# A two-layer graph network on one core: the dense stage's turn in halves with constants in PSUM, and the second layer's sums scaled into a bank of their own

## The edit

In the dense stage TensorE turns a chunk in two halves through one PSUM bank of 512 columns where it used two banks, and ScalarE takes the halves with two Relu passes. The bank set free holds three constants or small sums of VectorE's passes: the batch-norm factor `bn_b`, the layer-norm factors of the rows that VectorE normalises, and the sums of `centre`. In the second layer ScalarE scales a finished bank into a PSUM bank of its own, `shown`, out of which VectorE adds; the seed of a later bank then waits for the scaling alone, and comes behind it in program order, and the scaling waits until VectorE has added the bank before. TensorE reads the registers of two batches at once and waits once for both.

```
-        NW_DIS, NW_SUM, NW_VAR, NW_STD, NW_OUT = range(5)
+        ps_turn, ps_const, ps_v = ps[:, 2048:2560], ps[:, 2560:3072], ps[:, 3072:4096]
+        bn_b, x1_sums = ps_const[:, 0:D], ps_const[:, D:D + ROWS]
+        FACTORS = (COPIED - EARLY) * DVE_ROWS
+        factors_c = ps_const[:, D + ROWS:D + ROWS + 2 * FACTORS].rearrange("p (i n) -> p i n", i=2)
+        HALF = ROWS * D // 2
...
-                def relu_turned(m):
-                    act.wait_ge(turned, m + 1)
+                def relu_turned(m, half):
+                    act.wait_ge(turned, 2 * m + half + 1)
                     if m >= 2:
                         act.wait_ge(v_psum, m - 1)
-                    act.activation(rT[m % 2], ps_turn, ACT.Relu).then_inc(rT_made, 1)
+                    act.activation(rT[m % 2][:, half * HALF:(half + 1) * HALF], ps_turn, ACT.Relu).then_inc(rT_made, 1)
...
                 for j in range(len(slots) + 5):
                     each(j - 2, gelu)
+                    each(j - 3, relu_first)
                     if chunk_in(j - 4) in root_after:
                         root(chunk_in(j - 4))
                     each(j - 3, square)
                     if EARLY <= j < CHUNKS:
                         rows(j)
-                    each(j - 3, relu_turned)
+                    each(j - 3, relu_second)
...
-                def turn(m):
+                def turn(m, half):
                     pe.wait_ge(centred, m + 1)
-                    if m:
-                        pe.wait_ge(rT_made, m)
-                    for j in range(ROWS // 2):
-                        last = pe.transpose(ps_turn[:, j * P:(j + 1) * P], hd_of(m)[:, j * P:(j + 1) * P], ident[:, :])
+                    if m or half:
+                        pe.wait_ge(rT_made, 2 * m + half)
+                    for j in range(ROWS // 4):
+                        at = half * HALF + j * P
+                        last = pe.transpose(ps_turn[:, j * P:(j + 1) * P], hd_of(m)[:, at:at + P], ident[:, :])
...
                 for j in range(len(slots) + 5):
-                    each(j - 3, turn)
+                    each(j - 3, turn_first)
                     each(j - 5, weigh)
+                    each(j - 3, turn_second)
                     each(j - 1, z_sum)
...
-                    scale, mean2 = (norm_x[:, i, m * ROWS:m * ROWS + DVE_ROWS] for i in range(2))
+                    scale, mean2 = (factor(i, m) for i in range(2))
...
-                        dve.tensor_tensor(t3(z[m % 2], D), rows, over_r(bn_b[:, :], ROWS), ALU.mult).then_inc(agg_in_z, 1)
+                        dve.tensor_tensor(t3(z[m % 2], D), rows, over_r(bn_b, ROWS), ALU.mult).then_inc(agg_in_z, 1)
...
-                    dve.reduce_sum(nw_of(NW_SUM, m), t3(xd_of(m), D), AX_X)
+                    dve.reduce_sum(x1_sums, t3(xd_of(m), D), AX_X)
...
-AHEAD = ACC - 1
+AHEAD = ACC
...
+        shown = ps[:, ACC * SLOT:ACC * SLOT + 512]
...
                 def seed(b):
                     act.wait_ge(seed_in[b % SEED_RING], 16 * (b // SEED_RING + 1))
                     if b >= ACC:
-                        act.wait_ge(added, act.value_load(done_tab[0:1, b - ACC:b - ACC + 1], min_val=1, max_val=TURNS))
+                        act.wait_ge(scaled, 1 + b - ACC + 1)
...
                 def scale(b):
-                    act.wait_ge(batches_done, act.value_load(done_tab[0:1, b:b + 1], min_val=1, max_val=TURNS)
-                                if b < BANKS - 1 else BATCHES + OH_RING)
+                    if b:
+                        turn_before = act.value_load(done_tab[0:1, b - 1:b], min_val=1, max_val=TURNS)
+                    if b < BANKS - 1:
+                        done = act.value_load(done_tab[0:1, b:b + 1], min_val=1, max_val=TURNS)
+                    else:
+                        done = BATCHES + OH_RING
+                    if b:
+                        act.wait_ge(added, turn_before)
+                    act.wait_ge(batches_done, done)
                     act.wait_ge(x1_in[b % XS_RING], 16 * (b // XS_RING + 1))
                     for t in range(TILES_BANK):
-                        at = bank_of(acc, b)[:, t, :]
                         n = (BANKS - 1 - b) * TILES_BANK + t
-                        last = act.activation(at, at, ACT.Identity, scale=dis_t[:, n:n + 1])
+                        last = act.activation(shown[:, t * D:(t + 1) * D], bank_of(acc, b)[:, t, :], ACT.Identity, scale=dis_t[:, n:n + 1])
...
                 for b in range(BANKS):
+                    scale(b)
                     if b + AHEAD < BANKS:
                         seed(b + AHEAD)
-                    scale(b)
...
                     for r in range(OH_RING):
-                        at = i * STEP_TAB + r * 2 * BATCH
-                        _, columns = nc.values_load_multi_w_load_instructions(
-                            step_tab[0:1, bass.ds(at, 2 * BATCH)], engines=[mybir.EngineType.PE],
-                            min_val=0, max_val=(ET - 1) * D, skip_runtime_bounds_check_because=clamped)
+                        if r % 2 == 0:
+                            _, pair = nc.values_load_multi_w_load_instructions(
+                                step_tab[0:1, bass.ds(i * STEP_TAB + r // 2 * PAIR_TAB, PAIR_TAB)],
+                                engines=[mybir.EngineType.PE], min_val=0, max_val=(ET - 1) * D,
+                                skip_runtime_bounds_check_because=clamped)
+                            wait_alone(pe, seeded, needs[r] & 127)
+                            wait_alone(pe, groups_in, needs[r + 1] & 127)
+                        columns = pair[r % 2 * 2 * BATCH:(r % 2 + 1) * 2 * BATCH]
...
-                        wait_alone(pe, seeded, needs[r] & 127)
-                        wait_alone(pe, groups_in, needs[OH_RING + r] & 127)
                         wait_alone(pe, hot_made, i * OH_RING + (r + 1))
...
-                        dve.tensor_tensor(row, t3(ps[:, bass.ds(at_bank, SLOT)], 2 * D)[:, :, 0:D], row, ALU.add)
+                        dve.tensor_tensor(row, t3(ps[:, bass.ds(at_bank, 512)], D), row, ALU.add)
```

More of the change, by code:

```diff
@@ L55 @@
 DVE_ROWS = 5
+COPIED = 43
 S_RING = 8
@@ L80 @@
 assert BANKS + 1 < 128 and MSG_GROUPS < 128
-STEP_TAB = OH_RING * (2 * BATCH + 2)
+PAIR_TAB = 2 * 2 * BATCH
+STEP_TAB = OH_RING // 2 * (PAIR_TAB + 2)
 TURN_TAB = 3
@@ L150, in build @@
         b2_b = sb("b2_b", [P, D])
-        bn_b = sb("bn_b", [P, D])
         b_rows = w_ea[0:1, 0:512]
@@ L172, in build @@
         sums_tmp = sb("sums_tmp", [P, 7, ROWS])
-        nw = sb("nw", [P, 5, S_RING, ROWS])
+        nw = sb("nw", [P, 4, S_RING, ROWS])
         vecs = sb("vecs", [1, 3, D])
@@ L476, in build, with factor @@
         z = [ps[:, 0:1024], ps[:, 1024:2048]]
-        ps_turn, ps_v = ps[:, 2048:3072], ps[:, 3072:4096]
-        NW_DIS, NW_SUM, NW_VAR, NW_STD, NW_OUT = range(5)
+        ps_turn, ps_const, ps_v = ps[:, 2048:2560], ps[:, 2560:3072], ps[:, 3072:4096]
[3 more added lines that the diff above has]
+        HALF = ROWS * D // 2
+        def factor(i, m):
+            if EARLY <= m < COPIED:
+                return factors_c[:, i, (m - EARLY) * DVE_ROWS:(m - EARLY + 1) * DVE_ROWS]
+            return norm_x[:, i, m * ROWS:m * ROWS + DVE_ROWS]
+        NW_DIS, NW_VAR, NW_STD, NW_OUT = range(4)
         root_after = [m for m in range(CHUNKS) if m % 2 or m == CHUNKS - 1]
@@ L691, in rows @@
                     if m >= H_RING:
-                        act.wait_ge(turned, m - H_RING + 1)
+                        act.wait_ge(turned, 2 * (m - H_RING) + 2)
                     for r in range(DVE_ROWS, ROWS):
@@ L723, in square, with relu_first, relu_second @@
                     act.activation(sq_d, hd_of(m), ACT.Square).then_inc(squared, 1)
-                def relu_turned(m):
-                    act.wait_ge(turned, m + 1)
+                def relu_turned(m, half):
+                    act.wait_ge(turned, 2 * m + half + 1)
                     if m >= 2:
                         act.wait_ge(v_psum, m - 1)
-                    act.activation(rT[m % 2], ps_turn, ACT.Relu).then_inc(rT_made, 1)
+                    act.activation(rT[m % 2][:, half * HALF:(half + 1) * HALF], ps_turn, ACT.Relu).then_inc(rT_made, 1)
+                def relu_first(m):
+                    relu_turned(m, 0)
+                def relu_second(m):
+                    relu_turned(m, 1)
                 for j in range(len(slots) + 5):
                     each(j - 2, gelu)
+                    each(j - 3, relu_first)
                     if chunk_in(j - 4) in root_after:
@@ L817, in _, with turn_first, turn_second @@
                 pe.wait_ge(vecs_copied, 1)
-                def turn(m):
+                def turn(m, half):
                     pe.wait_ge(centred, m + 1)
-                    if m:
-                        pe.wait_ge(rT_made, m)
-                    for j in range(ROWS // 2):
-                        last = pe.transpose(ps_turn[:, j * P:(j + 1) * P], hd_of(m)[:, j * P:(j + 1) * P], ident[:, :])
```

(53 more changed lines are left out.)

## What the kernel has to compute

```
h = relu(layernorm(x))
xl, xr, e = h @ W_l + b_l, h @ W_r + b_r, edge_attr @ W_e
alpha = softmax over the edges of one target of att . leaky_relu(xl[src] + xr[dst] + e)
out = segment_sum(xl[src] * alpha, dst) + bias
x = x + gelu(batchnorm(out) + h)
h = relu(layernorm(x))
dis = 1 / sqrt(1 + in-degree)
v = h @ W2
out = segment_sum(v[src] * dis[src] * dis[dst], dst) + v * dis * dis + b2
x = x + out
```

## Baseline

| | before |
|---|---|
| median of 3 runs | 2175.68 us |
| lowest, highest | 2162.03, 2181.32 us |
| time of the profiled execution | 2166.72 us |
| its span in the trace | 2164.9 us |
| granted TensorE clock, mean | 0.785 |
| busy: TensorE / VectorE / ScalarE / GpSimd | 1186.0 / 1543.7 / 1070.4 / 1561.9 us |
| edge stage | 0 to about 1080 us |
| dense stage | about 1080 to 1601 us |
| second layer | 1601.6 us to the end |

### One profiled run, no edit

The page is one execution under the profiler, slowest core; times in us unless marked ns, Lnnn a source line. Parts: engine busy times, 40 slices in busy tenths (PEclk is TensorE's granted clock), DMA queues, the critical chain, the costliest instruction groups (busy, mean ns, idle before and its releaser), DMA issues. The chain is left out here.

```text
span 2164.9 us, 32940 instructions
## 1 busy us (share of the span) xinstructions
PE 1186.0 (55%) x7045; PEld 875.5 (40%) x7046; DVE 1543.7 (71%) x4465; ACT 1070.4 (49%) x2783; POOL 1561.9 (72%) x1593
## 2 busy tenths in 40 slices
PE   0431724517172451716278888888855656666665
PEld 0220523405052340515144454455535555555564
DVE  6446767486776747676758898989856676777777
ACT  1442635426263542626248888888724444444431
POOL 5777777777777777777777777777737777777750
PEclk9765866759586675858568888888878899999999
DMA  6631333324133332312057888878658888887751
GB/s 96 93 99 25 110 78 97 89 56 126 30 108 78 97 89 56 101 25 70 26 170 221 247 250 250 250 237 256 206 135 187 185 195 182 186 185 173 170 118 24
DMA packets 446220, 290.92 MB, mean 134 GB/s; under 512 B 363313, under 2 KB 389489, under 8 KB 446097
## 3 DMA queue, kind: packets, MB, share of 16 engines
q1 hardware_dynamic: 387831, 237.18, 40.3%
q0 software_dynamic: 50496, 52.34, 11.4%
q10 hardware_dynamic: 7770, 0.21, 1.1%
HBM read 172.86 MB, written 116.72 MB: 134 GB/s over the span
## 5 line engine op out<-in xcount | busy, mean ns | idle before, releaser
L603 POOL DMA_INDIRECT work<-in_x,idx_stage x784 | 770.4, 983 | 250.6 <-issue 238.3
L432 POOL DMA_INDIRECT agg<-rec,row_i x392 | 409.9, 1046 | 128.7 <-issue 119.3
L1314 POOL DMA_INDIRECT rec<-vt,edge_tab x392 | 369.8, 943 | 122.7 <-issue 108.5
L1394 PE MATMUL ps<-rec,work 128*128 x2368 | 336.6, 302 | 208.4 <-issue 93.6
L1394 PEld LDWEIGHTS ps<-rec,work 128*128 128x128 f32 x2368 | 308.9, 211 | 236.8 <-issue 236.8
L644 ACT ACTIVATE work<-work,small 128x64 f32<-128x64 f32 x784 | 265.8, 426 | 112.3 <-DVE small L878 112.3
L762 PE MATMUL ps<-ident,work 128*128 128x128 f32 x392 | 78.7, 362 | 428.9 <-ACT work L644 428.8
L762 PEld LDWEIGHTS ps<-ident,work 128*128 128x128 f32 x392 | 60.8, 186 | 439.4 <-ACT work L644 439.4
L1337 ACT ACTIVATE ps<-ps,rec 128x64 f32<-128x64 f32 x784 | 168.3, 302 | 125.6 <-PE ps L1394 124.3
L1425 DVE TENSOR_TENSOR work<-ps,norm_x 128x1024 f32<-128x1024 f32 x152 | 185.6, 1221 | 51.6 <-PE ps L1394 47.1
L695 ACT ACTIVATE work<-work,norm_x 128x64 f32<-128x64 f32 x539 | 183.1, 426 | 0.7 <-DVEq L1080 0.7
(11 more groups left out here) (230 smaller groups left out, 2166.6 us busy)
## 6 DMA issues: line engine op xcount, KB each, us to landing
work<-in_x SPq DMA_DIRECT2D x98, 512.0 KB, 4.5
agg<-work SPq DMA_DIRECT2D x49, 520.0 KB
work<-agg SPq DMA_DIRECT2D x49, 520.0 KB, 5.4
x1t<-work SPq DMA_DIRECT2D x49, 512.0 KB, 6.3
vt<-work SPq DMA_DIRECT2D x49, 512.0 KB
work<-vt SPq DMA_DIRECT2D x98, 256.0 KB
work<-x1t SPq DMA_DIRECT2D x98, 256.0 KB
out_x<-work SPq DMA_DIRECT2D x97, 256.0 KB, 3.1
```

The source lines that it names most:

```text
L432: pool.indirect_dma_start(agg, bass.IndirectOffsetOnAxis(ap=row_i[:, a:a + 1].bitcast(U32), axis=0), rec[:, a, 0:ROW], None, bounds_check= ...
L603: pool.indirect_dma_start(xg[s][:, a:a + D], None, x, bass.IndirectOffsetOnAxis(ap=idx_stage[s][:, i:i + 1].bitcast(U32), axis=0), bounds_ ...
L1314: pool.indirect_dma_start(msgs[:, i * D:(i + 1) * D], None, vt, bass.IndirectOffsetOnAxis(ap=src_e[:, i:i + 1].bitcast(U32), axis=0), boun ...
L1394: last = pe.matmul(acc[:, bass.ds(to[k], 2 * D)], onehot[:, r * OH + k * P:r * OH + (k + 1) * P], over_r(msgs[:, bass.ds(of[k], D)], 2), s ...
```

## On the chip

Run time went up by 1.5%.

The changed kernel takes 2202.94 us (median of 4 runs, 2196.01 to 2208.17) where the kernel before takes 2169.26 us in the same comparison: a ratio of 1.0148, with a 95% interval of 1.0086 to 1.021. It is slower by about 34 us, where a fall of 39 us was forecast.

What follows compares the result with a forecast made beforehand. The prediction took the second layer as bound by a ScalarE-VectorE ring and the dense stage by a nearly gapless VectorE. It summed 37 + 5 - 3 = 39 us off 2175.7 us, so 2137 us, range 2112 to 2163 us.

Steps and rivals of the forecast that it cites:

- 3 us lost: Dense stage: ScalarE's 1.00 us Relu becomes two 0.60 us passes, the first ahead of VectorE's squares; 3 us lost.
- The prediction's rival: Dense stage's first Relu delays squares, 29 us; second layer waits for TensorE, keeps 20 us: 2185 us; no own chance given.
- the ring between ScalarE and VectorE: Second layer: seed leaves the add, seed, scale, add cycle; each wait shrinks about 0.65 us, about 37 us gained.
- reading TensorE's registers for two batches at once: Batches: a third of TensorE's own 0.62 us gaps goes, counting mostly in the last 20 to 25 batches; 5 us gained.
- VectorE's wait for the scaling: Second layer: 57.3 us in 350 us, some 37 waits of 1.56 us, each to shrink to 0.9 us; 24 us gained.
- Reading constants out of PSUM: Dense stage: VectorE reading a constant from PSUM shortens no pass that the rows show.
- VectorE's wait for Gelu: Dense stage: VectorE's only large wait, 16.9 us in 400 us; otherwise nearly without a gap, so the stage hardly gains.

## Looking back

### Why the prediction was wrong

**The main cause.** The kernel became slower because the dense stage's first Relu pass waits for TensorE's product with W2, and was put ahead of the squares in ScalarE's program. ScalarE stood still 95.4 us for that product, VectorE 80.4 us for the squares, and the dense stage went from 499.6 to 577.4 us. With the squares moved ahead of that Relu, one line, the kernel took 2132.95 us instead of 2202.94 us; with a third buffer for the turned chunk, in the old order, so that the Relu hardly waits for the product, 2130.91 us. Either gives back about 70 us, nearly all that the dense stage had lost, and what is left is the second layer's gain on the kernel before (2171.26 us in that comparison).

**The step that failed.** The prediction said of the dense stage that one Relu pass becomes two, that "the first stands ahead of the squares that VectorE reduces", and put this at 3 us lost. It gave no working for the 3 us, and named the pass's own 0.60 us and not what the pass waits for. The wait on the product was in the code before, in the same words, but there the Relu stood last in ScalarE's round, some 5 to 6 us after Gelu, when the product was long done: the trace before shows 4.8 us of that wait in 49 passes. At the front it costs: the product starts only after VectorE has emptied its PSUM columns and TensorE has turned the first half, and ends about 2.0 us after Gelu. Measured, the dense stage lost 77.8 us where the 3 us stood: 1.46 us more per chunk, or 69 us over 47 chunks, and the rest as the pipeline drains at the stage's end. Some 67 us of it go when the wait is mended; the other 10 us stay in both mended kernels (510 us for 499.6 us), and their cause is open. In four traces of the old dense stage it took 499.6 to 506.3 us.

**The case for the other side.** The prediction's rival, which gave 2185 us, named the right place, squares late in every chunk, but again by the pass's own 0.60 us, 29 us in all. With the third buffer the pass is still ahead of the squares, and VectorE waits 11.3 us for them: alone it would not have turned the result.

**The granted clock.** TensorE's granted clock, a mean over its two levels of 1.2 and 2.4 GHz, was 0.79 in the dense stretch of 1150 to 1550 us and 0.86 before, and the products with W2 took 128.4 us in all where they took 101.9 us. So part of the wait for them, up to 0.54 us a chunk, may be the clock's. But the lower clock came with the order and went with it: with the squares moved ahead it was 0.86 again and the products took 106.9 us.

**The second layer: near in its sum, wrong in its terms.** Forecast were 42 us, 37 us for taking the seed out of the ring between ScalarE and VectorE (VectorE adds, ScalarE seeds, then scales, and VectorE adds again) and 5 us for reading TensorE's registers for two batches at once. The traces show 40.9 us, and the new second layer behind the old dense stage gave 41 us. But the ring's edit alone took the kernel from 2171 to 2166 us, 5 us, and the registers' edit alone to 2232 us, 60 us slower: that 37 and 5 us added up to about the right gain was luck. The step that failed is the one that took VectorE's wait for the scaling, 57.3 us in a stretch of 350 us, as if shortening each wait shortened the stage. With the ring's edit alone that wait fell by 17.3 us over the stretch in which batches run, and VectorE's wait for TensorE grew by 11.6 us: TensorE, with 2.05 us of products and 1.06 to 1.43 us of its own gap in most batches, was nearly as tight a limit.

The registers were priced by the gap that they shorten, and not by the waits that they bring forward: the seeds of two batches are now asked for ahead of the first. With that edit alone TensorE's own gaps fell from 93.6 to 45.0 us, but it waited for seeds 11 times for 5.8 us on the mean (18 times for 1.2 us before), and 112.3 us for one-hots (64.5 us before); the products took 38.5 us longer at a granted clock of 0.80 for 0.93. With both edits it waits for seeds no less, 69.5 us in 27 waits of 2.6 us. What is gone then are 39.7 us of its own gaps and 48.1 us of its wait for one-hots. That the one edit needs the other is shown by the four times: 2171 us with neither, 2166 us with the ring's alone, 2232 us with the registers' alone, 2131 us with both. Why the one-hots come late with the registers' edit alone and not with both, and which of its waits came first, is not shown.

**Points that held.** Reading constants out of PSUM shortened no pass of VectorE (1.24 us before and after for the sum that reads the batch-norm factor), and VectorE's wait for Gelu hardly changed (17.9 us for 16.9 us in 400 us).

### What to carry to other kernels

When a pass is split or moved forward in an engine's program, list what it waits for at the new place, and what stands behind it there: here its own duration was the smaller price. A wait that cost nothing at the end of a round cost 1.5 us a round at its front, and one more buffer, or one line of order, took it away. Where two engines limit a stage by turns, neither one's edit can be priced from its own waits; try the edits alone and together before keeping or dropping either.

### What the runs showed of the hardware that had not been expected

GpSimd's scatter instructions became shorter, 1046 ns to 982 ns on the mean of 392, with the same median (969 and 970 ns), and with the old dense stage beside the new second layer they were at 1060 ns again. The timeline of the kernel before shows which were long (L432 is the scatter):

```profile
1301.96 0.49 DVE L1092 SCALAR_TENSOR_TENSOR work<-work,norm_x 128x320 f32<-128x320 f32 x1
...
1302.01 1.29 POOL L432 DMA_INDIRECT agg<-rec,row_i  x1 [0.30 <-issue]
...
1303.61 0.97 POOL L432 DMA_INDIRECT agg<-rec,row_i  x1 [0.30 <-issue]
...
1304.13 1.23 DVE L1145 TENSOR_TENSOR ps<-work,bn_b 128x1024 f32<-128x1024 f32 x1
...
1304.88 1.31 POOL L432 DMA_INDIRECT agg<-rec,row_i  x1 [0.31 <-issue]
```

The two that start while VectorE runs a pass with two inputs in SBUF take 1.29 and 1.31 us, the one between them 0.97 us; after the change, with one of the two inputs in PSUM, all ten between 1300 and 1312 us take 0.97 us. How long a scatter is held depends on how much of VectorE's pass is left. Over the dense stage before, one that starts with 0.36 us of such a pass left takes 1.20 us, with 0.79 us left 1.62 us, with 1.15 us left 1.98 us: all 81 long ones between 1105 and 1590 us start within such a pass and end 0.82 to 0.85 us after it. Those that start with under 0.14 us left, or before the pass does, take their 0.97 us. The Trainium skill, page "SBUF — State Buffer", section "Who interferes with whom", says that a VectorE instruction with two SBUF inputs contends with a GpSimd instruction that reads SBUF. These scatters read their row numbers there, and the trace agrees, with 0.1 to 1.0 us for each that was held. The same section infers that the making of descriptors is not held by a `tensor_tensor` of this kind. Here the issues of indirect transfers were held by one (L1145), and the measurement decides. Shorter scatters brought no time: the last scatter started at 1529.3 us instead of 1561.6 us, and GpSimd, after ten gathers more, stood idle for 128.7 us until the dense stage was done.
